# Layer-norm of the routing stage moved from VectorE to ScalarE, expert choice reading the logits where they lie

## The diff under test

ScalarE now writes the normalised rows, as x * rstd + (-mean * rstd), four activations per group, after it has computed the square root for the sequence variance. VectorE computes the new column nmrA = -mean * rstd, with one small operation, in place of the four subtract-and-multiply passes. The choice of the first expert reads the logits from the rows that ScalarE copied out; the copy into Lg is gone, and Lg is written for the first time when the best expert is masked.

```diff
--- before.py
+++ after.py
@@ -168,6 +168,7 @@
         row_at = sb("row_at", [P, LIST], I32); expert_at = sb("expert_at", [P, LIST + 1], I32); pair_at = sb("pair_at", [P, LIST + 3], I32); eight_at = sb("eight_at", [P, (LIST - 3) // 4], I32)
         st = sb("st", [P, GT, 6]); mv = sb("mv", [P, GT, 2]); ve = sb("ve", [P, GT]); rstd = sb("rstd", [P, GT])
         xn = sb("xn", [P, GT, D]); xn2 = part(GT * D).rearrange("p (t d) -> p t d", d=D)
+        nmrA = sb("nmrA", [P, GT])
         st2, st3 = (sb(f"st{k}", [P, GT, 6]) for k in (2, 3))
         mv2, mv3 = (sb(f"mv{k}", [P, GT, 2]) for k in (2, 3))
         ve2, ve3, rstd2, rstd3 = (sb(f"{n}", [P, GT]) for n in ("ve2", "ve3", "rstd2", "rstd3"))
@@ -207,10 +208,10 @@
         zeroed = sem("zeroed")
         bias_masked = signal("bias_masked", GT)
 
-        a_st = signal("a_st", 2 * GT + 1); a_sqrt = signal("a_sqrt"); a_rstd = signal("a_rstd"); a_xn = signal("a_xn", GT)
+        a_st = signal("a_st", 2 * GT + 1); a_sqrt = signal("a_sqrt"); a_rstd = signal("a_rstd", 2); a_xn = signal("a_xn", GT)
         a_T = signal("a_T", lead=1); a_h = signal("a_h"); a_dve = signal("a_dve", 8); a_sq = signal("a_sq"); a_rv = signal("a_rv")
         a_rT = signal("a_rT", lead=1); a_row = signal("a_row", lead=2)
-        best = signal("best", 13); a_pos = signal("a_pos"); placed = signal("placed", 4, lead=1)
+        best = signal("best", 12); a_pos = signal("a_pos"); placed = signal("placed", 4, lead=1)
         idx_ready = signal("idx_ready"); slot_free = signal("slot_free", lead=2); scattered = [sem(f"scattered{c}") for c in range(2)]
         listed = sem("listed"); paired = sem("paired"); pads_ready = sem("pads_ready"); pads_done = sem("pads_done"); spare_done = sem("spare_done")
         gate_act = sem("gate_act"); gate_dve = sem("gate_dve")
@@ -704,6 +705,14 @@
                 hold(act, a_st, g)
                 act.activation(rstd[:, :], ve[:, :], ACT.Sqrt).then_inc(a_sqrt.sem, 1)
 
+            def normalise(g):
+
+                hold(act, a_rstd, g)
+                hold(act, a_T, g - 1)
+                for s in range(GT):
+                    act.activation(xn[:, s, :], X[:, bass.ds(g * GT + s, 1), :].rearrange("p o d -> p (o d)"), ACT.Identity,
+                                   bias=nmrA[:, s:s + 1], scale=rstd[:, s:s + 1]).then_inc(a_xn.sem, 1)
+
             def affine(g, c):
 
                 hold(act, a_T, g)
@@ -725,6 +734,7 @@
 
 
             deviation(0)
+            normalise(0)
             act.wait_ge(ld_first, 16 * N_FIRST)
             act.wait_ge(pe_set, E_HYP1)
             step(act.activation(gammaT[:, :], W[0][:, 0:B], ACT.Relu, bias=hb[:, 0:1]))
@@ -746,6 +756,7 @@
             act.wait_ge(act_set, 7)
             step(act.activation(sD[:, :], sD[:, :], ACT.Ln, bias=1.0))
             assert n[0] == A_SET, n[0]
+            normalise(1)
             affine(1, 1)
             with act.Fori(0, (NG - 2) // 2) as i:
                 for c in range(2):
@@ -754,6 +765,7 @@
                     copy_rows(g, c)
                     deviation(g + 2)
                     deviation_over_time(g + 1)
+                    normalise(g + 2)
                     affine(g + 2, c)
             squares(NG - 1, (NG - 1) % 2)
             copy_rows(NG - 2, (NG - 2) % 2)
@@ -946,15 +958,18 @@
 
             def measured(g):
 
+                if isinstance(g, int) and g == 0:
+                    stats(lambda s: tile_of(g, s), a_st, g)
+                    return
+                hold(dve, a_xn, g - 1)
                 stats(lambda s: tile_of(g, s), a_st, g)
 
             def normalised(g):
 
                 hold(dve, a_sqrt, g)
                 dve.reciprocal(rstd[:, :], rstd[:, :]).then_inc(a_rstd.sem, 1)
-                hold(dve, a_rstd, g)
-                hold(dve, a_T, g - 1)
-                normalise(lambda s: xn[:, s, :], lambda s: tile_of(g, s), a_xn, g)
+                hold(dve, a_rstd, g, 1)
+                dve.scalar_tensor_tensor(out=nmrA[:, :], in0=mv[:, :, 0], scalar=-1.0, in1=rstd[:, :], op0=ALU.mult, op1=ALU.mult).then_inc(a_rstd.sem, 1)
 
             seg = [h.rearrange("d (b s) -> d b s", s=S) for h in hA]
 
@@ -988,7 +1003,7 @@
                 ins.then_inc(best.sem, 1)
                 dve.wait_ge(best.sem, best.upto(g, k))
 
-            def choose(g, k, m, which):
+            def choose(g, k, m, which, Lg):
 
                 mval = m[:, bass.ds(g * GT, GT)]
                 pick(g, k, dve.tensor_reduce(out=mval, in_=Lg, axis=AX.X, op=ALU.max))
@@ -999,11 +1014,11 @@
 
             def best_two(g, c):
                 hold(dve, a_row, g)
-                pick(g, 1, dve.tensor_copy(Lg, hrow[:, c, :, P:P + NE]))
-                choose(g, 2, m1, 0)
-                pick(g, 7, dve.scalar_tensor_tensor(out=Lg, in0=sel[:, 0, bass.ds(g * GT, GT), :], scalar=MASKED, in1=Lg, op0=ALU.mult, op1=ALU.add))
-                choose(g, 8, m2, 1)
-                pick(g, 13, dve.tensor_tensor(both[:, 0:GT, :], sel[:, 0, bass.ds(g * GT, GT), :], sel[:, 1, bass.ds(g * GT, GT), :], ALU.add))
+                logits = hrow[:, c, :, P:P + NE]
+                choose(g, 1, m1, 0, logits)
+                pick(g, 6, dve.scalar_tensor_tensor(out=Lg, in0=sel[:, 0, bass.ds(g * GT, GT), :], scalar=MASKED, in1=logits, op0=ALU.mult, op1=ALU.add))
+                choose(g, 7, m2, 1, Lg)
+                pick(g, 12, dve.tensor_tensor(both[:, 0:GT, :], sel[:, 0, bass.ds(g * GT, GT), :], sel[:, 1, bass.ds(g * GT, GT), :], ALU.add))
 
             def place_rows(g, c):
```

## The computation

```python
mu = x.mean(-1, keepdims=True)
var = x.var(-1, keepdims=True)
h = (x - mu) * jax.lax.rsqrt(var + 1e-05) * ln_g + ln_b
h_norm = (h - h.mean(1)) * jax.lax.rsqrt(h.var(1) + 1e-08)   # over each sequence
...
h = h_norm * gamma[:, None, :] + beta[:, None, :]
probs = jax.nn.softmax(h_flat @ router_w, axis=-1)
gates, idx = jax.lax.top_k(probs, 2)                          # 2 of 8 experts
...
y = sum of the two chosen experts' MLPs (128 -> 512 -> 128, relu), weighted
return x + y
```

## The kernel as it stood

| | before |
|---|---|
| median of 3 runs | 572.57 us |
| profiled execution, its own time and span | 571.4 us, 569.6 us |
| stretch 39 to 109 us (70 us, routing loop): busy PE, VectorE, ScalarE, GpSimd | 21.71, 57.06, 22.24, 49.16 us |
| same stretch: mean busy share of the DMA engines | 0.83 |
| stretch 132 to 290 us (158 us, experts): busy PE | 146.93 us |

### Its profile

How to read it: one execution, slowest core, us unless ns; L and a number is a source line. 1 busy time by engine, 2 the same in 40 slices (tenths; PEclk the granted TensorE clock), 3 DMA queues, 4 the chain that set the end, 5 groups by cost and what they waited for, 6 DMA issues and landing times.

```text
span 569.6 us, 17956 instructions
## 1 busy us (share of the span) xinstructions
PE 425.1 (75%) x5519; PEld 338.3 (59%) x5520; DVE 366.9 (64%) x1086; ACT 305.2 (54%) x536; POOL 325.6 (57%) x385
## 2 busy tenths in 40 slices
PE   2232233415999988999995069999999999999980
PEld 1121222315888787888885036668776767778750
DVE  3488888586444433444440478999889998766563
ACT  2533141302666555666662036676788888877660
POOL 7777667774778962400004888777768654332340
PEclk9999999999999999999996578999999999999996
DMA  4699777732454333221211111100001100000001
GB/s 122 137 297 169 148 150 144 145 103 61 121 135 114 78 79 78 66 72 55 60 44 41 41 38 36 31 22 25 26 17 31 35 12 21 21 4 20 13 27 37
DMA packets 119607, 40.92 MB, mean 72 GB/s; under 512 B 86734, under 2 KB 113730, under 8 KB 119554
## 3 DMA queue, kind: packets, MB, share of 16 engines
q1 hardware_dynamic: 112939, 29.09, 23.0%
q0 software_dynamic: 5232, 10.77, 6.2%
q10 hardware_dynamic: 1383, 0.34, 0.3%
HBM read 27.90 MB, written 12.27 MB: 71 GB/s over the span
## 4 chain that ended last, share of the span: by engine, by line
PE 61%; DVE 16%; issue 8%; SPq 5%; POOL 4%; ACT 2%; DMA 2%; DVEq 1%; POOLq 0%
PE W L1472 12%; PE PS L1481 10%; PE W L1542 5%; PE W L1583 5%; PE W L1592 5%; PE W L1561 4%; PE PS L1401 3%; PE W L1551 3%; PE W L1506 3%; PE PS L1531 2%; DVE xn L942 2%; PE PS L1465 2%; DMA X<-x_dram 2%; POOL ROOM L602 2%; PE W L1519 1%
## 5 line engine op out<-in xcount | busy, mean ns | idle before, releaser
L1472 PE MATMUL W<-EXP,hid 128*128 x568 | 81.5, 287 | 10.3 <-issue 6.3
L1159 DVE TENSOR_TENSOR hid<-PS,B1E 128x512 f32<-128x512 f32 x71 | 49.1, 692 | 60.4 <-PE PS L1481 44.9
L1472 PEld LDWEIGHTS W<-EXP,hid 128*128 128x128 f32 x568 | 69.5, 193 | 22.7 <-issue 21.9
L556 POOL DMA_INDIRECT expert_in_rows<-ROOM,pos_g x64 | 64.7, 1011 | 26.3 <-issue 19.2
L1481 PE MATMUL PS<-ROOM 128*128 128x128 f32 x568 | 77.7, 281 | 0.9 <-ACT ROOM L778 0.9
L782 ACT ACTIVATE hid<-hid 128x512 f32<-128x512 f32 x71 | 44.7, 630 | 54.8 <-DVE hid L1159 53.9
L1481 PEld LDWEIGHTS PS<-ROOM 128*128 128x128 f32 x568 | 71.5, 198 | 1.5 <-issue 1.5
L624 POOL TENSOR_TENSOR EXP<-EXP,mx 128x512 f32<-128x512 f32 x32 | 33.7, 1053 | 31.4 <-DVE mx L1234 31.1
L786 ACT ACTIVATE ROOM<-EXP 128x512 f32 x72 | 45.4, 630 | 11.3 <-DVE eight_at L1121 4.2
L583 POOL TENSOR_TENSOR BIAS<-BIAS,ot x32 | 39.4, 1271 | 15.7 <-DMA BIAS<-fside_Bx16xSxS_dram 15.7
L1167 DVE TENSOR_TENSOR ROOM<-W,B2E 128x128 f32<-128x128 f32 x71 | 20.7, 292 | 36.0 <-PE W L1472 22.5
(11 more groups left out here) (282 smaller groups left out, 985.4 us busy)
## 6 DMA issues: line engine op xcount, KB each, us to landing
BIAS<-fside_Bx16xSxS_dram SPq DMA_DIRECT2D x128, 64.0 KB
ROOM<-expert_in_rows SPq DMA_DIRECT2D x71, 64.0 KB
expert_out_rows<-ROOM SPq DMA_DIRECT2D x71, 64.0 KB
EXP<-L_cond_exp_w_dram SPq DMA_DIRECT2D x1, 2048.0 KB, 9.3
out_dram<-ot SPq DMA_DIRECT2D x8, 256.0 KB, 2.3
expert_in_rows<-ROOM,pos_g POOLq DMA_INDIRECT x64
w<-L_cond_W_dram SPq DMA_DIRECT2D x2, 256.0 KB
B2E<-L_cond_exp_b_dram SPq DMA_DIRECT2D x1, 512.0 KB, 9.4
```

The costliest lines, as they stand in the source:

```text
L556: pool.indirect_dma_start(out=hrows[:, :], out_offset=bass.IndirectOffsetOnAxis(ap=pos_g[:, c, k, t:t + 1], axis=0), in_=hrow[:, c, t, 0:D ...
L1159: dve.tensor_tensor(hid[:, 0, 2 + c, :].rearrange("p (c n) -> p c n", c=FC), PS[:, c, :].rearrange("p (c n) -> p c n", c=FC), bc(B1E[:, ba ...
L1472: ins = pe.matmul(W[2 + c][:, 0:P], hid[:, 0, 2 + c, k * P:(k + 1) * P], W2E[:, bass.ds(last_expert, 1), k, :].rearrange("p o d -> p (o d) ...
```

## Expected

The prediction took SyncE's queue to limit the gain of a faster routing loop to 3.5 us, less a few tenths for slower BIAS loads: 572.57 - 3.3 = 569.3 us, range 567.0 to 571.6.

## On the chip

Faster: a run takes 1.1% less time than it did.

The kernel takes 565.23 us after the change (median of four runs, 564.22 to 566.09) against 571.79 us before (four runs, 570.36 to 572.68): 6.6 us less, a ratio of 0.9885 with a 95% interval of 0.9862 to 0.9907. The forecast was 569.3 us, with a range of 567.0 to 571.6.

The account below looks back on a forecast made before the run.

Parts of the forecast that it names:

- VectorE gains about 1.1 us per turn: Routing loop: VectorE loses the logits copy and four normalising passes, gains one small operation; roughly 1.1 us less per turn.
- GpSimd then runs back to back, its last scatter comes some 6 us earlier: GpSimd's scatters: no more waits for positions from 38.75 us on, so the last scatter comes some 6 us earlier.
- ScalarE's longer work hides in the slack of 1.7 us before VectorE needs the affine step: Routing loop: affine step ends some 0.4 us later, VectorE needs it 0.8 us earlier; a slack of 1.7 us covers both.
- a way to a slower kernel: Routing loop: ScalarE's longer chain makes VectorE wait each turn, kernel about 574 us; slower by over 0.5% had chance 0.06.
- SyncE's queue can gain at most the 2.0 us that it waited for the counts and the 1.5 us that it waited for the scatters; the rest is lost there: SyncE's queue behind its BIAS loads: gain at most 3.5 us; the other 2.5 us of GpSimd's gain are lost.
- The few tenths that were taken off: DMA engines: BIAS loads share them with scatters that now come earlier, so a few tenths of a us come off the gain.
- The experts start when the tile load comes: Start of the expert stage: GpSimd's earlier scatters do not suffice; SyncE's queue limits the gain to at most 3.5 us.
- The later stages are bound elsewhere and just start earlier: Stages after routing: bound by TensorE, they just start earlier, giving 569.3 us for the kernel.

## Looking back

### Why the prediction was right in the way and wrong in the size

The main cause of the 6.6 us is time taken off VectorE. A turn of its routing loop fell from 11.67 to 10.50 us, so the positions of the last group were written 6.72 us earlier. The first bias add of the expert stage follows those positions by a fixed chain of VectorE's own work, 20.7 us before and 20.6 us after the change, and came 6.83 us earlier. The stages behind it kept their lengths to within a microsecond. That this chain decides when the first add comes was shown by lengthening it alone: with 16 more small operations in it, 3.9 us, the first add came 3.96 us later in the kernel before although the first tile load stayed within 0.04 us, and the time rose from 571.8 to 578.0 us; in the kernel after the change the same operations moved the first add by 3.92 us, and the time was 569.8 us.

- *VectorE gains about 1.1 us per turn.* Right: 1.17 us. With the normalisation moved alone the turn was 10.86 us and the kernel 4.3 us faster; with the copy of the logits left out alone it was 11.40 us and 2.1 us faster. The two add up to 6.4 of the 6.6 us.
- *GpSimd then runs back to back, its last scatter comes some 6 us earlier.* Right: it ended 6.83 us earlier, at 121.92 us.
- *ScalarE's longer work hides in the slack of 1.7 us before VectorE needs the affine step.* Not quite: four activations took 1.65 us and not the estimated 1.2, and the affine step ended 0.9 us later behind VectorE's reciprocal (3.57 against 2.67 us) and not 0.4. The slack was used up, and VectorE waits 0.1 to 0.2 us for the affine step in each turn. The prediction had named this wait as a way to a slower kernel; it came, but too small to turn the sign.
- *SyncE's queue can gain at most the 2.0 us that it waited for the counts and the 1.5 us that it waited for the scatters; the rest is lost there.* This term of the sum failed: the first tile load gained 5.61 us. Both waits went, as forecast, 2.0 and 1.6 us. The other 2.1 us came from the BIAS loads ahead of them, which ended at 112.23 us and not at 114.30. The bound was taken from one execution, in which they ended late, with one issue of 1.44 us among them against the usual 0.33; in the five other traces with 96 loads ahead they ended between 111.97 and 113.27 us. In the kernel before with only VectorE's later chain lengthened, whose routing loop is the same, they ended at 112.64 us and the wait for the counts was 3.6 us and not 2.0. The few tenths that were taken off, because earlier scatters would slow the BIAS loads, did not show: after the change these ended earlier.
- *The experts start when the tile load comes.* This step failed too: the tile load was not the last thing that the first add waited for. TensorE had the first tile's matmuls done 1.98 us before VectorE's first add, since VectorE was still at its lists. An estimate shows what that is worth. Where 16 more BIAS loads held the tile load back, the first add stood 5.4 us behind it (140.30 - 134.91). With the forecast gain of 3.5 us at the tile load, the first add would have come at 130.22 - 3.5 + 5.4 = 132.1 us, a gain of 5.0 us and not 3.3. So about half of what the forecast lacked at the first add (6.83 - 3.3 = 3.5 us) lies in this step, and half in the bound on the queue. The sum stopped at the engine that issues the load and did not follow the other arm of the join, the point where the add needs both TensorE's matmuls and VectorE's own lists to be done.
- *The later stages are bound elsewhere and just start earlier.* Right: from the first to the last bias add of the expert stage it is 161.7 us before and 161.0 after, and from there to the end 270.8 and 271.0.

What the next limit is can be read too. After the change the first tile's matmuls end at 129.67 us, 0.65 us before the first add; where the add had to wait for them, it came 0.27 us behind them, so VectorE's arm is the later one by only 0.4 us. TensorE does not feel even that: ahead of the second layer's first matmuls it stood idle for 0.74 us before the change, and now they follow without a gap. So a still faster VectorE should gain next to nothing unless the tile load comes earlier too. Moving BIAS loads does not help there. With 16 fewer ahead of the pads, the tile load came only 0.2 us earlier, the expert stage grew from 161.0 to 167.0 us, and the kernel took 570.3 us.

The Trainium skill's page "Perfetto Trace Analysis" (section Optimization Strategy) advises to find the gaps on the engine of interest and what ended them. The trace agrees, with a caution: the 1.19 us of VectorE ahead of the first add are put down to issue in one trace and to TensorE in the other, and in both its own last list operation ended just that long before.

### What to carry to other kernels

Where a stage starts at a join, follow every arm (every engine whose work the start needs) back from the first instruction that needs all of them, here the bias add, and not only the arm whose wait is largest; the slack of each arm is what bounds a gain. A wait read from one execution behind a long row of DMA issues is worth a microsecond or two less or more in the next, so it should not be used as a hard bound. And ask whether the engine that gets faster has a chain of its own to the next stage: here the 6.72 us that VectorE's loop gained reached the first add in full, because VectorE's own lists stood between the two.

### What the runs showed of the hardware that was not expected

A 128-column activation with a column for its scale and one for its bias took 0.48 us on ScalarE (four in 1.65 us, as they overlap), while the affine step on 512 columns, which also has both columns and reads PSUM, took 0.78 us: a quarter of the columns is far from a quarter of the time. Two activations on 128 columns in the same trace, Sin and Tanh, with no such column of their own, took 0.31 us each. On VectorE the same four passes had taken 1.12 us, so the work became dearer by moving, and paid because ScalarE had almost all of that time to spare.

The Trainium skill's page "VectorE: DVE Perf Modes" (section The TRN2 errata) says that instructions with SBUF sources, on ScalarE as on VectorE, pay a fixed cost each, so many small tiles pay it per tile. The trace agrees in kind, by the 0.48 and 0.31 us above; an estimate from that page's table, 224 cycles and one per column at 1.2 GHz, would be 0.29 us for 128 columns, close to the 0.31 us and well below the 0.48 us measured here. The difference goes with the two columns, but no run here takes them away alone.

The more BIAS loads SyncE's queue issues during the expert stage, the longer it is: in the kernel after the change it took 157.1 us from first to last add with 16 of them, 161.0 us with 32 and 167.0 us with 48, one trace each. The kernel before and the two with half of the change, with 32 loads, took 161.1 to 162.3 us. Whether the loads do it, or GpSimd's masking of BIAS that waits for them, was not tried.
